# A decoder layer kernel: the first sequence begun one group sooner, first values ahead of next queries and keys, a layer0 part ahead of the sixth scores by key

## The chip, the cores and the metric

The kernel runs on one core of one Trainium2 chip. The metric is the time of one execution on the device in microseconds (us): the median of the runs, 2183.49 us before the change (three runs, 2180.5 to 2187.31).

## The reference

A decoder layer without biases in its norms, for 32 batch elements of 256 tokens of width 256, float32:

- Self-attention: 16 heads of 16, one projection to queries, keys and values with a bias, a causal mask, softmax, an output projection with a bias; then x = layernorm(x + result).
- Cross-attention onto a context of 77 tokens per element: 16 heads of 64, no mask, no biases; the context's keys and values don't depend on x; then x = layernorm(x + result).
- A feed-forward network with weights of +1 and -1: the first layer works on x and -x side by side (256 to 1024), relu and doubling, the second 1024 to 1024, relu and doubling, the third 1024 to 256, each with a scalar factor; then x = layernorm(x + result).

## The kernel before, in words

Five instruction streams are written out by hand, one for each engine (SyncE, called SP, issues the DMAs), and tied together by counting semaphores. Each engine works its own list in order, so the position of a call in a list is a decision.

**Numbers in two parts.** Most matmuls hold float32 data as a high part (rounded to the type that TensorE takes at speed) and a low part (the rest), and add three products: high x high, high x low, low x high. ScalarE writes the high part from PSUM, VectorE then the low part. So a step that feeds on a transposed input waits for ScalarE and then for VectorE. The feed-forward network does the same with two products in float16, since its weights are exact.

**First phase (lines 1521 to 1550 on TensorE).** The keys and the values (already multiplied by the output projection) of all 32 contexts are made and saved to DRAM. The contexts are taken as 22 tiles of 112 rows in six groups, g = 0 to 5; for each group there are eight steps j. In a step TensorE makes the values of block j (`context_values`, L1168), the value outputs of the step before (`value_outputs`, L1185) and the keys of block j (`context_keys`, L1154). ScalarE and VectorE copy them out (`keys_out` L568; `value_outputs_out`, L585 on ScalarE for one half, L820 on VectorE for the other, two buffers by turns), and SP saves them (`save_value_outputs` L307, two DMAs, and `save_keys` L297). The transposes of the next group's context (`ctx_transposes`, L1140) stand at the end of step j = 1. Between the steps of groups 4 and 5 lies the start of batch element 0: its input is loaded (SP, at (4, 1), L442), transposed (4, 2), made into queries (4, 3), keys (4, 4) and values (4, 5); SP lays the queries and keys out for the scores with DMAs (`query_stacks_begin` at (4, 5), `query_stacks_end` at (4, 6), `key_stacks` at (4, 7)); from (5, 2) TensorE makes scores by query for the row maxima (`scores_by_query`, L1269 and L1270), which wait for the stacks.

**Main part.** `attention(i, f, g)` is one pass: the attention of element i, the feed-forward network of the element before it (f = i - 1; layer0 and layer1) and the last layer of the one before that (g = i - 2; layer2), woven together, and the start of element i + 1. Passes 0 and 1 and the last, 31, stand outside the loop; 2 to 30 are a loop. The diff touches the middle of the pass on TensorE:

- `transposed_inputs(i + 1)` and `transposed_x2(f)` (L1193): transposes into PSUM; ScalarE copies each out high (L595, L731), VectorE low (L867, L1024).
- `queries_keys(i + 1, 0)`: the queries of the next element, 12 matmuls (L1204), wait for the transposed input, high and low. ScalarE takes them out with the bias (L601). `queries_keys(i + 1, 1)`: the keys, likewise.
- `values(i, g)`: probabilities times values for four heads of element i, 16 matmuls with 32 output columns each (L1296). They wait for GpSimd's causal mask on the probabilities (L505). After values(i, 1) ScalarE copies the output (`self_output`, L658), and two DMAs repack it.
- `scores_by_key(i, n)`: the scores of two heads, four matmuls (L1281) into one of two pairs of PSUM banks. From n = 2 they wait until ScalarE has made probabilities n - 2 from the pair (`self_probs`, L653).
- `layer0(f, m)` (`filler0`): four matmuls (L1228).

ScalarE's list in this stretch: probabilities 0 to 2, negated maximum, transposed x, probabilities 3, transposed x2, queries (two), output copy 0, probabilities 4, 5, 6, keys (two), probabilities 7, relu.

**Tail.** After pass 31 the network of the last element runs alone: layer0 into four banks of its own (`LAST_BANKS`: 0, 1, 4, 5), layer1 by quarters (`layer1_until`, L1245 and L1246), layer2. VectorE makes the low part after each relu (L845). In the loop a layer1 quarter q < 4 waits for three or four of these, since layer0 there uses banks 0 and 1 by turns.

Of the kernel before, what the change touches and what calls it, by code (L numbers as in the profile page):

```python
# [20 lines left out]
def nth(i, per, k):  # L21

    return i * per + k


def decoder_layer(nc, x, ctx, w_qkv, b_qkv, w_proj, b_proj, w_q, w_k, w_v, w_o, k0, k1, k2, s0, s1, s2, out):
    B, S, D = x.shape
# [6 lines left out]
    TB = S // P  # L34
    NP = H // 2
    KX = w_q.shape[1] // P
    KF = F // P
# [15 lines left out]
    with ExitStack() as stack:  # L53
# [228 lines left out]
        def _(sp):  # L282
# [150 lines left out]
            for g in range(NG):  # L433
                for j in range(KX):
                    if j:
                        save_value_outputs(g, j - 1)
                    elif g:
                        save_value_outputs(g - 1, KX - 1)
                    save_keys(g, j)
                    if (g, j) == (4, 1):  # L440
                        sp.wait_ge(w_bin, 4)
                        sp.dma_start(x_in[:], x[0].rearrange("(b p) d -> p b d", p=P)).then_inc(x_loaded, 16)  # L442
                    if (g, j) == (4, 5):
                        sp.wait_ge(zero_saved, 16)
                        query_stacks_begin(0)
                    if (g, j) == (4, 6):
                        query_stacks_end(0)
                    if (g, j) == (4, 7):
                        key_stacks(0)
                    if (g, j) == (5, 6):  # L450
                        stack_max(0, 0)
                if g + 2 < NG:
                    load_ctx(g + 2)
                if g == 0:
                    sp.wait_ge(w_low[3], 4)
                    sp.dma_start(stage_q, w_q.rearrange("(k p) n -> p k n", p=P)).then_inc(w_in[4], 16)
                if g == 1:
                    sp.wait_ge(w_low[4], 4)
                    sp.dma_start(kb0, k0.rearrange("(k p) n -> p k n", p=P)).then_inc(kb_in[0], 16)
                    sp.dma_start(kb2, k2.rearrange("(k p) n -> p k n", p=P)).then_inc(kb_in[0], 16)  # L460
                if g == 2:
                    sp.wait_ge(w_bin, 2)
                    sp.dma_start(kb1, k1.rearrange("(k p) n -> p k n", p=P)).then_inc(kb_in[1], 16)
# [76 lines left out]
        def _(act):  # L540
# [196 lines left out]
            for g in range(NG):  # L737
                for j in range(KX):
                    values_high(g, j)
                    if j:  # L740
                        value_outputs_out(g, j - 1)
                    elif g:
                        value_outputs_out(g - 1, KX - 1)
                    keys_out(g, j)
                    if j == 1 and g + 1 < NG:
                        ctx_high(g + 1)
                    if (g, j) == (4, 2):
                        transposed_x(0, 0)
                    if (g, j) == (4, 3):
                        act.wait_ge(small_in, 16 * 10)  # L750
                        queries_keys(0, 0, 1)
                    if (g, j) == (4, 4):
                        queries_keys(0, 1, 0)
                    if (g, j) == (5, 6):
                        negated_max(0, 0, (0, S))
                    if g < 2 and j >= 4:
                        split_high(g + 3, j - 4)
                    if g == 0 and j == 0:
                        context_weights_high(0, 1)
                        context_weights_high(1, 1)  # L760
                        context_weights_high(2, 1)
# [14 lines left out]
        def _(dve):  # L776
# [299 lines left out]
            for g in range(NG):  # L1076
                for j in range(KX):
                    values_low(g, j)
                    if j:
                        value_outputs_out(g, j - 1)  # L1080
                    elif g:
                        value_outputs_out(g - 1, KX - 1)
                    if j == 1 and g + 1 < NG:
                        ctx_low(g + 1)
                    if (g, j) == (4, 2):
                        dve.wait_ge(const_pool, N_CONST)
                        transposed_x(0, 0)
                    if (g, j) in ((4, 3), (4, 4)):
                        for m in (2 * j - 6, 2 * j - 5):
                            queries_keys(0, m, 4 - j)  # L1090
                    if (g, j) == (4, 5):
                        self_values(0, 1)
                    if g == 5 and j >= 2 and j != 6:
                        self_max(0, j - 2 - (j > 6), 0)
                    if g < 2 and j >= 4:
                        split_low(g + 3, j - 4)
                    if (g, j) == (1, 1):
                        coefficients()
                    if (g, j) in ((2, 4), (2, 5)):
                        binary_outer(j - 4)  # L1100
                    if (g, j) in ((3, 4), (3, 5), (3, 6)):
                        binary_middle(j - 4)
                    if g == 0 and j == 0:
                        context_weights_low(0, 1)
                        context_weights_low(1, 1)
                        context_weights_low(2, 1)
# [22 lines left out]
        def _(pe):  # L1129
# [100 lines left out]
                if m % 2:  # L1230
                    last.then_inc(pe_z0, 1)

            def layer1(f, q):

                m, part = q // 4, q % 4
                u = m // 2
                if q < 4:
                    pe.wait_ge(d_r0, nth(f, 4, max(q + 1, 3)))
                if q == 8:
                    pe.wait_ge(d_r0, nth(f, 4, 4))  # L1240
                if q % 8 == 0 and u >= 2:
                    pe.wait_ge(d_r1, nth(f, 4, u - 1))
                for kk in (2 * part, 2 * part + 1):
                    dst = ps[:, u % 2, (m % 2) * S:(m % 2 + 1) * S]
                    pe.matmul(dst, w1[:, kk, m * P:(m + 1) * P], r0_h[:, kk, :], start=kk == 0, stop=False)  # L1245
                    last = pe.matmul(dst, w1[:, kk, m * P:(m + 1) * P], r0_l[:, kk, :], start=False, stop=kk == KF - 1)  # L1246
                if q % 8 == 7:
                    last.then_inc(pe_z1, 1)
# [154 lines left out]
            def attention(i, f, g, more=True):  # L1403
# [25 lines left out]
                if f is not None:  # L1429
                    if g is not None:  # L1430
                        pe.wait_ge(d_y3, nth(g, 2, 1))
                    transposed_x2(f)
                if more:
                    queries_keys(i + 1, 0)
                values(i, 0)
                values(i, 1)
                scores_by_key(i, 4)
                scores_by_key(i, 5)
                filler0(0)
                scores_by_key(i, 6)  # L1440
                filler0(1)
                if more:
                    queries_keys(i + 1, 1)
                scores_by_key(i, 7)
# [73 lines left out]
            for g in range(NG):  # L1518
                pe.wait_ge(a_ct, g + 1)
                pe.wait_ge(d_ct, g + 1)  # L1520
                for j in range(KX):
                    context_values(g, j)
                    if j:
                        value_outputs(g, j - 1)
                    elif g:
                        value_outputs(g - 1, KX - 1)
                    context_keys(g, j)
                    if j == 1 and g + 1 < NG:
                        ctx_transposes(g + 1)

                    if (g, j) == (4, 2):
                        pe.wait_ge(a_ct, NG)
                        pe.wait_ge(d_ct, NG)
                        transposed_inputs(0, 0)
                    if (g, j) == (4, 3):
                        pe.wait_ge(w_low[3], 4)
                        queries_keys(0, 0, 1)
                    if (g, j) == (4, 4):
                        queries_keys(0, 1, 0)
                    if (g, j) == (4, 5):  # L1540
                        self_values(0, 1)
                    if (g, j) == (5, 2):
                        pe.wait_ge(const_pool, N_CONST)
                        pe.wait_ge(d_v, 1)
                        pe.wait_ge(q_stacked, 112)
                        pe.wait_ge(k_stacked, 96)
                    if (g, j) == (5, 6):
                        pe.wait_ge(d_mx, 16)
                        transposed_max(0, 0, (0, S))
                    if (g, j) == (5, 7):  # L1550
                        pe.wait_ge(a_nm, 1)
                    if g == 5 and j >= 2 and j != 6:
                        scores_by_query(0, j - 2 - (j > 6), 0)
# [15 lines left out]
            pe.wait_ge(d_y3, nth(B - 2, 2, 2))  # L1569
            for m in range(KF):  # L1570
                layer0(B - 1, m, LAST_BANKS)
            layer1_until(B - 1, 0, 4 * KF)
            for blocks in (range(0, 6), range(6, KF)):
                for b in range(TB):
                    layer2(B - 1, b, blocks, 6)


# [23 lines left out]
```

## Time and profile before

| | |
|---|---|
| median of the runs | 2183.49 us (2180.5 to 2187.31, three runs) |
| profiled execution | 2188.87 us, its span 2187.2 us |
| mean granted TensorE clock | 0.991 |
| TensorE busy | 2113.9 us, 97% |
| VectorE busy | 1500.9 us, 69% |
| ScalarE busy | 1133.0 us, 52% |
| GpSimd busy | 669.5 us, 31% |

The span is the time from the first to the last instruction of the profiled execution; the execution takes a little longer. A matmul is shown from its start to a modelled end; the next one starts before that end, so busy time on TensorE is not work at its peak, and two starts are the better measure of a gap. A line "x4" merges four like instructions in a row. "[0.19 <-DVE xt_l L867]" is idle time before an instruction and what ended it.

### The profile page before, as it was taken

What the parts mean: (1) busy time and instruction counts of PE and PEld (TensorE: products, weight loads), DVE (VectorE), ACT (ScalarE), POOL (GpSimd) and SP (SyncE); (2) the same over time, 40 slices, a digit from 0 to 9 for tenths busy, and PEclk for the clock granted to TensorE, in tenths of its full rate; (3) what the DMA queues carried; (4) which work ended last, traced back from release to release, by engine and by line L of the source; (5) the groups of instructions that cost most, each with busy time, mean ns of one, the idle gap of its engine ahead of it and who ended that gap; (6) DMA issues with size and microseconds to landing.
All of it is one profiled execution on the core that took longest, in us unless ns stands there. A gap on an engine that the chain in (4) does not pass through costs nothing.

```text
span 2187.2 us, 54589 instructions
## 1 busy us (share of the span) xinstructions
PE 2113.9 (97%) x18572; PEld 1869.4 (85%) x18572; DVE 1500.9 (69%) x4647; ACT 1133.0 (52%) x2571; POOL 669.5 (31%) x751
## 2 busy tenths in 40 slices
PE   8998789999999999999999999999999999999998
PEld 7887678888888888888888888888888888888887
DVE  5554467777777777777777777777777777777764
ACT  5554445555555554555555555555555555555553
POOL 2000222333333333333333333333333333333331
PEclk9999899999999999999999999999999999999999
DMA  8997533233323333322333233333223332333310
GB/s 257 310 295 229 127 74 68 66 63 72 74 51 73 77 77 77 77 66 65 63 72 73 52 73 77 77 77 77 65 65 64 72 71 54 73 77 77 77 44 10
DMA packets 180579, 196.57 MB, mean 90 GB/s; under 512 B 50130, under 2 KB 135154, under 8 KB 180466
## 3 DMA queue, kind: packets, MB, share of 16 engines
q1 hardware_dynamic: 180532, 195.94, 38.6%
q8 instruction: 30, 0.49, 0.1%
q14 instruction: 17, 0.14, 0.0%
HBM read 69.37 MB, written 58.87 MB: 59 GB/s over the span
## 4 chain that ended last, share of the span: by engine, by line
PE 83%; ACT 6%; issue 4%; DVE 4%; DMA 1%; POOL 1%; SPq 1%; ACTq 0%; POOLq 0%; DVEq 0%
PE ps L1204 13%; PE ps L1387 11%; PE ps L1245 9%; PE ps L1246 9%; PE ps L1353 5%; PE ps L1281 5%; PE ps L1213 4%; PE ps L1296 3%; PE ps L1228 3%; PE ps L1185 3%; PE ps L1270 3%; PE ps L1154 3%; PE ps L1371 3%; PE ps L1168 2%; ACT probs L653 2%
## 5 line engine op out<-in xcount | busy, mean ns | idle before, releaser
L1245 PE MATMUL ps<-r_h,w 128*128 128x256 f16 x2048 | 461.8, 273 | 1.6 <-DVE r_l L845 1.6
L1246 PE MATMUL ps<-r_l,w 128*128 128x256 f16 x2048 | 460.6, 273 | 0.0
L859 DVE CUSTOM_DVE_ANT_0 junk<-ps,causal 128x128 bf16<-128x128 f32 (+1 forms) x1024 | 331.3, 356 | 125.8 <-PE ps L1270 114.9
L505 POOL TENSOR_SCALAR_AFFINE_SELECT probs<-probs 128x512 f32<-128x512 f32 x256 | 163.0, 637 | 459.7 <-ACT probs L653 455.3
L528 POOL TENSOR_TENSOR rstd<-var_eps,minus_half 128x2 f32<-128x2 f32 x96 | 66.7, 694 | 671.1 <-DVE var_eps L834 671.1
L628 ACT ACTIVATE p2r<-ps,low 128x77 f32<-128x77 f32 x1024 | 242.1, 338 | 44.0 <-DVE low L898 43.2
L519 POOL TENSOR_TENSOR p<-p2r,inv 128x308 f32<-128x308 f32 x256 | 201.1, 786 | 197.2 <-DVE inv L909 193.5
L1387 PE MATMUL ps<-vo_h,p2t 128*128 128x256 f32 (+1 forms) x1280 | 239.3, 290 | 8.0 <-DVE p2t L916 8.0
L1245 PEld LDWEIGHTS ps<-r_h,w 128*128 128x128 f16 x2048 | 200.2, 98 | 35.7 <-issue 9.5
L591 ACT ACTIVATE r_h<-ps 128x512 f16<-128x512 f32 x256 | 148.8, 597 | 154.3 <-PE ps L1246 139.2
L845 DVE SCALAR_TENSOR_TENSOR r_l<-ps,r_h 128x512 f16<-128x512 f32 x256 | 172.9, 687 | 75.3 <-ACT r_h L591 75.2
L1246 PEld LDWEIGHTS ps<-r_l,w 128*128 128x128 f16 x2048 | 200.4, 98 | 22.4
L653 ACT ACTIVATE probs<-ps 128x768 f32<-128x768 f32 x256 | 200.4, 810 | 33.5 <-PE ps L1281 25.6
L1387 PEld LDWEIGHTS ps<-vo_h,p2t 128*128 128x128 f32 (+1 forms) x1280 | 187.7, 190 | 20.5 <-issue 16.5
L513 POOL TENSOR_TENSOR vo_l<-vo,vo_h 128x1024 fp32r<-128x1024 f32 (+1 forms) x96 | 190.7, 2014 | 29.8 <-DVE x L839 29.8
L1281 PE MATMUL ps<-q_st,k_bd 128*128 128x256 f32 x1024 | 166.9, 295 | 4.6 <-DMA q_st<-neg_max 2.5
L1353 PE MATMUL ps<-k_bd,q 128*128 128x154 f32 x1024 | 158.4, 297 | 3.2 <-ACT p2r L628 0.5
L637 ACT ACTIVATE p2t<-ps 128x512 fp32r<-128x512 f32 (+1 forms) x192 | 98.5, 530 | 121.3 <-PE ps L1371 121.3
L916 DVE TENSOR_TENSOR p2t<-ps,p2t 128x512 fp32r<-128x512 f32 (+1 forms) x192 | 112.6, 600 | 67.1 <-ACT p2t L637 67.0
L1353 PEld LDWEIGHTS ps<-k_bd,q 128*128 128x128 f32 x1024 | 141.5, 189 | 13.5 <-ACT p2r L628 12.0
L1281 PEld LDWEIGHTS ps<-q_st,k_bd 128*128 128x128 f32 x1024 | 134.0, 189 | 21.9 <-ACT probs L653 10.9
L898 DVE TENSOR_REDUCE low<-ps 128x4 f32<-128x308 f32 x256 | 120.9, 472 | 36.2 <-PE ps L1353 34.5
(145 smaller groups left out, 4742.7 us busy)
## 6 DMA issues: line engine op xcount, KB each, us to landing
vo_scratch<-vo_out SPq DMA_DIRECT2D x80, 448.0 KB, 5.1
vo<-vo_scratch SPq DMA_DIRECT2D x64, 512.0 KB
q_st<-p2t SPq DMA_DIRECT2D x192, 128.0 KB
k_bd<-p2t SPq DMA_DIRECT2D x192, 128.0 KB, 6.0
q<-q SPq DMA_DIRECT2D x128, 128.0 KB, 2.1
k_bd<-k_scratch SPq DMA_DIRECT2D x64, 154.0 KB, 3.6
x_in<-in_x SPq DMA_DIRECT2D x32, 256.0 KB, 2.7
out<-y SPq DMA_DIRECT2D x32, 256.0 KB, 6.4
```

The lines of the kernel that those rows point to most:

```text
L513: pool.tensor_tensor(vo_l[0:rows, n0:n1, :], vo[0:rows, n0:n1, :], vo_h[0:rows, n0:n1, :].bitcast(F32), ALU.subtract).then_inc(g_vo, 1)
L519: pool.tensor_tensor(unit_probs(t), raw, inv.unsqueeze(3).to_broadcast([P, TB, 2, SK]), ALU.mult)\
L628: last = act.activation(p2r[:, t % 4, j, :], ps[:, score_bank(t), j * SK:(j + 1) * SK], ACT.Exp, bias=low2[:, t, j:j + 1], scale=-1.0)
L653: act.activation(pr[:, n % 4, :, :], ps[:, b:b + 2, P:512], ACT.Exp, scale=SELF_SCALE).then_inc(a_p, 1)
L845: dve.scalar_tensor_tensor(r_l[:, 2 * u:2 * u + 2, :], ps[:, bank, :].rearrange("p (a t) -> p a t", a=2), 0.0, r_h[:, 2 * u:2 * u + 2, :], ...
L859: dve.tensor_tensor_reduce(out=junk[:, e, b * P:b * P + width], in0=ps[:, bank + b, e * width:(e + 1) * width], in1=causal[:, (1 - b) * P: ...
L1204: last = pe.matmul(dst, w[:, kk, cols], a[:, kk, :], start=kk == 0 and n == 0, stop=kk == KD - 1 and n == 2)
L1245: pe.matmul(dst, w1[:, kk, m * P:(m + 1) * P], r0_h[:, kk, :], start=kk == 0, stop=False)
L1246: last = pe.matmul(dst, w1[:, kk, m * P:(m + 1) * P], r0_l[:, kk, :], start=False, stop=kk == KF - 1)
L1281: last = pe.matmul(ps[:, 4 + 2 * (n % 2) + e, (1 - kb) * S:(2 - kb) * S], k_bd[:, e, n, kb * P:(kb + 1) * P], q_st[:, n, :], start=True, s ...
L1353: last = pe.matmul(ps[:, score_bank(t), b * 2 * SK:(b + 1) * 2 * SK], q2[:, t, b * P:(b + 1) * P], k2_bd[:, t, :], start=True, stop=True)
L1387: last = pe.matmul(ps[:, 6, b * D:(b + 1) * D], p[0:rows, at, b * P:(b + 1) * P], w[0:rows, at, :], start=g == 0 and n == 0 and k == 0 and ...
```

## The change

Three rearrangements and one wait. (1) In group 4 of the first phase the transposes of group 5 move from step 1 to step 0, and everything of element 0 moves one step (the diff's "group") earlier: its load on SP, its transposes, queries, keys, values and stacks, on all engines. (2) In each pass `values(i, 0)` goes in front of `queries_keys(i + 1, 0)`. (3) In each pass `layer0(f, 1)` goes in front of `scores_by_key(i, 6)`. (4) In the tail the first three quarters of layer1 wait only for the low parts that they read; layer2 there is written out in the order it had. Other engines' lists are unchanged in the main part.

```diff
--- before.py
+++ after.py
@@ -437,15 +437,15 @@
                     elif g:
                         save_value_outputs(g - 1, KX - 1)
                     save_keys(g, j)
-                    if (g, j) == (4, 1):
+                    if (g, j) == (4, 0):
                         sp.wait_ge(w_bin, 4)
                         sp.dma_start(x_in[:], x[0].rearrange("(b p) d -> p b d", p=P)).then_inc(x_loaded, 16)
-                    if (g, j) == (4, 5):
+                    if (g, j) == (4, 4):
                         sp.wait_ge(zero_saved, 16)
                         query_stacks_begin(0)
+                    if (g, j) == (4, 5):
+                        query_stacks_end(0)
                     if (g, j) == (4, 6):
-                        query_stacks_end(0)
-                    if (g, j) == (4, 7):
                         key_stacks(0)
                     if (g, j) == (5, 6):
                         stack_max(0, 0)
@@ -742,14 +742,14 @@
                     elif g:
                         value_outputs_out(g - 1, KX - 1)
                     keys_out(g, j)
-                    if j == 1 and g + 1 < NG:
+                    if j == (0 if g == 4 else 1) and g + 1 < NG:
                         ctx_high(g + 1)
+                    if (g, j) == (4, 1):
+                        transposed_x(0, 0)
                     if (g, j) == (4, 2):
-                        transposed_x(0, 0)
-                    if (g, j) == (4, 3):
                         act.wait_ge(small_in, 16 * 10)
                         queries_keys(0, 0, 1)
-                    if (g, j) == (4, 4):
+                    if (g, j) == (4, 3):
                         queries_keys(0, 1, 0)
                     if (g, j) == (5, 6):
                         negated_max(0, 0, (0, S))
@@ -1080,15 +1080,15 @@
                         value_outputs_out(g, j - 1)
                     elif g:
                         value_outputs_out(g - 1, KX - 1)
-                    if j == 1 and g + 1 < NG:
+                    if j == (0 if g == 4 else 1) and g + 1 < NG:
                         ctx_low(g + 1)
-                    if (g, j) == (4, 2):
+                    if (g, j) == (4, 1):
                         dve.wait_ge(const_pool, N_CONST)
                         transposed_x(0, 0)
-                    if (g, j) in ((4, 3), (4, 4)):
-                        for m in (2 * j - 6, 2 * j - 5):
-                            queries_keys(0, m, 4 - j)
-                    if (g, j) == (4, 5):
+                    if (g, j) in ((4, 2), (4, 3)):
+                        for m in (2 * j - 4, 2 * j - 3):
+                            queries_keys(0, m, 3 - j)
+                    if (g, j) == (4, 4):
                         self_values(0, 1)
                     if g == 5 and j >= 2 and j != 6:
                         self_max(0, j - 2 - (j > 6), 0)
@@ -1230,12 +1230,12 @@
                 if m % 2:
                     last.then_inc(pe_z0, 1)
 
-            def layer1(f, q):
+            def layer1(f, q, last_banks=False):
 
                 m, part = q // 4, q % 4
                 u = m // 2
                 if q < 4:
-                    pe.wait_ge(d_r0, nth(f, 4, max(q + 1, 3)))
+                    pe.wait_ge(d_r0, nth(f, 4, q + 1 if last_banks else max(q + 1, 3)))
                 if q == 8:
                     pe.wait_ge(d_r0, nth(f, 4, 4))
                 if q % 8 == 0 and u >= 2:
@@ -1430,15 +1430,15 @@
                     if g is not None:
                         pe.wait_ge(d_y3, nth(g, 2, 1))
                     transposed_x2(f)
+                values(i, 0)
                 if more:
                     queries_keys(i + 1, 0)
-                values(i, 0)
                 values(i, 1)
                 scores_by_key(i, 4)
                 scores_by_key(i, 5)
                 filler0(0)
+                filler0(1)
                 scores_by_key(i, 6)
-                filler0(1)
                 if more:
                     queries_keys(i + 1, 1)
                 scores_by_key(i, 7)
@@ -1525,19 +1525,19 @@
                     elif g:
                         value_outputs(g - 1, KX - 1)
                     context_keys(g, j)
-                    if j == 1 and g + 1 < NG:
+                    if j == (0 if g == 4 else 1) and g + 1 < NG:
                         ctx_transposes(g + 1)
 
-                    if (g, j) == (4, 2):
+                    if (g, j) == (4, 1):
                         pe.wait_ge(a_ct, NG)
                         pe.wait_ge(d_ct, NG)
                         transposed_inputs(0, 0)
-                    if (g, j) == (4, 3):
+                    if (g, j) == (4, 2):
                         pe.wait_ge(w_low[3], 4)
                         queries_keys(0, 0, 1)
+                    if (g, j) == (4, 3):
+                        queries_keys(0, 1, 0)
                     if (g, j) == (4, 4):
-                        queries_keys(0, 1, 0)
-                    if (g, j) == (4, 5):
                         self_values(0, 1)
                     if (g, j) == (5, 2):
                         pe.wait_ge(const_pool, N_CONST)
@@ -1569,10 +1569,12 @@
             pe.wait_ge(d_y3, nth(B - 2, 2, 2))
             for m in range(KF):
                 layer0(B - 1, m, LAST_BANKS)
-            layer1_until(B - 1, 0, 4 * KF)
-            for blocks in (range(0, 6), range(6, KF)):
-                for b in range(TB):
-                    layer2(B - 1, b, blocks, 6)
+            for q in range(4 * KF):
+                layer1(B - 1, q, last_banks=True)
+            layer2(B - 1, 0, range(0, 6), 6)
+            layer2(B - 1, 1, range(0, 6), 6)
+            layer2(B - 1, 0, range(6, KF), 6)
+            layer2(B - 1, 1, range(6, KF), 6)
 
 
 # ---- launch: one core; inputs and outputs as the reference has them ----
```

## Rows read from the trace of the kernel before

**Rows 1.** The page: engine, busy us (share of span) and instructions of each.

```profile
...
PE 2113.9 (97%) x18572; PEld 1869.4 (85%) x18572; DVE 1500.9 (69%) x4647; ACT 1133.0 (52%) x2571; POOL 669.5 (31%) x751
...
```

**Rows 2.** TensorE's waits, whole span: who for whom, us in total, times, longest.

```profile
...
PE ps L1296 <- POOL probs L505: 9.4, 31, 1.2
...
PE ps L1204 <- DVE xt_l L867: 7.8, 31, 1.5
...
```

**Rows 3.** TensorE, one loop pass: start, length, line, operation, count, idle before.

```profile
...
1023.09 0.60 PE L1193 MATMUL ps<-ident,x 128*128 128x128 f32 x4
1023.89 0.48 PE L1204 MATMUL ps<-xt_h,wqkv_h 128*128 128x256 f32 x2 [0.19 <-DVE xt_l L867]
...
1025.15 0.40 PE L1204 MATMUL ps<-xt_l,wqkv_h 128*128 128x256 f32 x2
1025.47 1.51 PE L1296 MATMUL ps<-probs,v 128*32 128x256 f32 x32
1026.91 1.21 PE L1281 MATMUL ps<-q_st,k_bd 128*128 128x256 f32 x8
1027.97 0.39 PE L1228 MATMUL ps<-x2t_h,w 128*128 128x256 f16 x2
1028.20 0.38 PE L1228 MATMUL ps<-x2t_l,w 128*128 128x256 f16 x2
1028.63 0.74 PE L1281 MATMUL ps<-q_st,k_bd 128*128 128x256 f32 x4
...
1029.44 0.38 PE L1228 MATMUL ps<-x2t_l,w 128*128 128x256 f16 x2
1029.58 0.49 PE L1204 MATMUL ps<-xt_h,wqkv_h 128*128 128x256 f32 x2
...
1033.66 0.86 PE L1296 MATMUL ps<-probs,v 128*32 128x256 f32 x16 [0.28 <-POOL probs L505]
1034.45 0.39 PE L1228 MATMUL ps<-x2t_h,w 128*128 128x256 f16 x2
...
```

**Rows 4.** ScalarE in the same pass.

```profile
...
1025.58 0.84 ACT L601 ACTIVATE p2t<-ps,bias_qk 128x256 fp32r<-128x256 f32 x2 [1.25 <-PE ps L1204]
1027.05 0.60 ACT L658 ACTIVATE q<-ps 128x512 f32<-128x512 f32 x1 [0.63 <-PE ps L1296]
1027.76 2.46 ACT L653 ACTIVATE probs<-ps 128x768 f32<-128x768 f32 x3
...
```

**Rows 5.** TensorE in the first phase, 156.9 to 204.6 us.

```profile
...
157.04 0.47 PE L1154 MATMUL ps<-ct_l,wk_h 128*128 128x336 f32 x2
157.35 0.47 PE L1168 MATMUL ps<-ct_h,wv_h 128*128 128x336 f32 x2
...
161.82 0.79 PE L1140 MATMUL ps<-ident,c_in 112*128 112x112 f32 x6 [1.02 <-DMA c_in<-in_ctx]
...
168.96 0.63 PE L1193 MATMUL ps<-ident,x_in 128*128 128x128 f32 x4 [3.05 <-DMA x_in<-in_x]
...
199.19 0.37 PE L1185 MATMUL ps<-wo_h,v2t_h 64*112 64x256 f32 x2
...
204.39 0.36 PE L1269 MATMUL ps<-k_bd,q_st 128*128 128x256 f32 x1 [2.76 <-DMA k_bd<-p2t]
...
```

**Rows 6.** SyncE's DMA queue, first phase: start, length of issuing, line, transfer.

```profile
...
159.14 1.97 SPq L297 DMA_DIRECT2D k_scratch<-k_out  x1
...
164.92 0.89 SPq L442 DMA_DIRECT2D x_in<-in_x  x1
...
```

**Rows 7.** ScalarE in the first phase, 174 to 208 us.

```profile
...
205.15 1.02 ACT L585 ACTIVATE vo_out<-ps 112x1024 f32<-112x1024 f32 x1 [5.40 <-DMA vo_scratch<-vo_out]
...
```

**Rows 8.** Busy time by engine (instructions), TensorE's granted clock, DMA share, GB/s.

```profile
...
170.00:174.00 4.00, 4.00 (x27) 3.54 (x26) 1.89 (x3) 1.69 (x3) 0.27 (x1) 0.57 0.12 40
...
```

**Rows 9.** TensorE in the tail, 2160 to 2165 us.

```profile
...
2163.38 0.28 PE L1245 MATMUL ps<-r_h,w 128*128 128x256 f16 x1 [1.11 <-DVE r_l L845]
...
```

**Rows 10.** VectorE in the tail, same stretch.

```profile
...
2161.44 2.48 DVE L845 SCALAR_TENSOR_TENSOR r_l<-ps,r_h 128x512 f16<-128x512 f32 x4
```

## Prediction

> **What bounds the kernel now.** I read the page first: TensorE is busy for 97% of the span and the next engine for 69% [rows 1], so a change pays only where TensorE stands still or is made to do more. Then the table of who waited for whom on TensorE: two waits recur 31 times each, once per batch element that has a successor, the queries of the next element on VectorE's low half of its transposed input (7.8 us in all) and the values on GpSimd's masked probabilities (9.4 us) [rows 2]. Then I read one pass of the main loop in order of time on TensorE and ScalarE [rows 3, 4], since that table counts idle time from the modelled ends of pipelined matmuls and so understates a gap between starts. Last came the first phase [rows 5 to 8] and the tail [rows 9, 10].
>
> **Part 1, values(i, 0) in front of queries_keys(i+1, 0).** Four transposes start at 1023.09 and end, as modelled, at 1023.69 [rows 3]. The next instruction may start 0.16 before such an end (a pair that starts at 157.04 ends at 157.51, the next starts at 157.35) [rows 5], so at 1023.53. The queries start at 1023.89, released by VectorE's low half [rows 3]. The gap is 0.36 us. The 16 matmuls of values(i, 0) need probabilities 0 and 1 and the negated maximum, all made before the stretch shown, so they can fill it, and when they have run (1024.4, below) the low half is there. What it costs is a second excursion into 32-column matmuls. 32 of them take 1.44 (1025.47 to 1026.91) and 16 take 0.79 (1033.66 to 1034.45): two halves apart cost 2 x 0.79 - 1.44 = 0.14 more. The step into them took 0.32 (1025.15 to 1025.47) where a pair of the queries' matmuls takes about 0.24: 0.09 more [rows 3]. Net gain 0.36 - 0.14 - 0.09 = 0.13, and scores_by_key(i, 4) starts at 1026.78 instead of 1026.91.
>
> A rule speaks against this part. The Trainium skill, "TensorEngine Tiling (Array Packing)", "Tiling Modes", "Key Properties", says that changing the tiling mode drains the engine. The rows agree that a change costs something, but at 0.09 in and 0.14 out. What a full drain at each of them would make of the sum is the second rival, worked out there from rows.
>
> **Part 2, layer0 part 1 in front of scores_by_key(i, 6).** Today the second pair of layer0 part 0 starts at 1028.20; a pair takes 0.23 (1027.97 to 1028.20), or 0.14 where an f32 matmul follows (1029.44 to 1029.58), so the scores could start at 1028.34 to 1028.43. They start at 1028.63: a gap of 0.20 to 0.29, taken as 0.25. It is the wait for probabilities 4, which ScalarE starts at 1027.76 (three of them in 2.46, so 0.82 each) and ends at 1028.58 [rows 3, 4]. Moved in front, the layer0 part covers that. Besides, one change of kind goes: eight scores and the step to f16 take 1.06 (1026.91 to 1027.97), four and the step take 0.81 - 0.23 = 0.58 (1028.63 to 1029.44 less one pair), so four alone take 0.48 and the step 0.10; in the new order the scores go straight on to queries_keys(i+1, 1). Gain 0.35.
>
> **Do the other engines keep up?** The queries start 0.54 later (1023.53 + 0.09 + 0.79 = 1024.41, rounded up to 1024.43). ScalarE begins their eviction 1.69 after their start (1025.58 - 1023.89), so at 1026.12, until 1026.96; the first output copy is ready at the same moment (values(i, 1) ends there) and runs 0.60 to 1027.57; probabilities 4 then start near 1027.65 and end at 1028.47. Scores 6 are reached at 1026.78 + 1.06 + 0.23 x 3 + 0.14 = 1028.67. The margin is 0.2, thin but positive. From queries_keys(i+1, 1) to values(i, 3) it is 4.08 today (1029.58 to 1033.66) [rows 3, 4], through ScalarE's eviction, probabilities 7 and GpSimd. That chain moves as a whole, so the wait of values on GpSimd stays (about 0.3 by the table), and the gain ahead of it passes through. GpSimd's queue holds only the masks there and VectorE's reciprocal starts no later than today, so I find nothing else late.
>
> Per pass 0.13 + 0.35 = 0.48, taken as 0.47. Bounds: 0.1 if scores 6 waits again and only part 1 counts; 0.71 if the split cost nothing. Passes 1 to 30 have it (pass 0 waits for a DMA behind, the last has no next queries): 30 x 0.47 = **14.1 us**, bounds 3 to 21.
>
> **Part 3, the first element one group sooner.** On TensorE this moves the transposes of the last context group, and everything of x[0], one step earlier. Two stalls stand there: 1.02 for the context's load (161.82) and 3.05 for x (168.96); then 2.76 for the key stacks (204.39) [rows 5]. These too are counted from modelled ends; between possible starts each is 0.16 longer. The load of x moves on SP past one pair of value saves and one key save: it is issued when the save at 159.14 ends (161.11) instead of at 164.92, lands 4.0 later at most (164.92 to 168.96), near 165 [rows 5, 6], and TensorE, which then comes to x only after 161.82 and a step of 3.3, doesn't wait for it. But the context's load doesn't move. Its transposes are reached a step sooner, when the step from 157.35 began, and still can't run before 161.82: the stall between starts is 161.82 - 157.35 = 4.47. The two of today are 1.18 + 3.21 = 4.39. So one long stall for two: +0.08. The slow stretch behind it (granted clock 0.57 from 170 to 174, so mostly at 1.2 GHz of 2.4, after the idle time at 168.96) [rows 8] comes once either way.
>
> At the key stacks I expect no gain either. The stacks move one step forward on SP's queue with all that is behind them. Today the value saves that stand behind them on SP go out late, and ScalarE's eviction into the buffer that they empty waited 5.40 us, to 205.15 [rows 7]; TensorE did not feel it, since it stood at the key stacks until 204.39. With the stacks a step earlier (3.3 us by the step above: 157.35 to 161.82 less the 1.18), the key wait goes, but the same late save holds the eviction of the step before, to 205.15 - 3.29 = 201.86, and it takes 1.02. The value outputs that need this bank stand at 199.19 today [rows 5], so TensorE stalls 202.9 - 199.2 = 3.7. Against today's 2.92 that is 0.8 more, with an equal slow stretch. Part 3 in sum: **+1.0 us**. Bounds: -4.6 if the save is in time (2.92, and 1.7 for a slow stretch: 4 us at 0.57 lose 4 x 0.43, [rows 8]); +4 if the longer stalls bring a second slow stretch each.
>
> **Part 4, the tail.** The last layer1 begins at 2163.38, after the third of VectorE's four evictions, which started at 2161.44 and take 0.62 each [rows 9, 10]. Now the first quarter needs one, the second two, and so on. The fourth quarter needs the fourth, done at 2163.92, where today it starts at 2163.38 + 3 x 0.45 = 2164.73 (four f16 matmuls at half of the pair's 0.23). **-0.75 us**, bounds 0 and -1.1. The layer2 loop written out keeps its order: nothing.
>
> **The sum.** -14.1 + 1.0 - 0.75 = -13.9 us. The profiled execution took 2188.87 (its span of 2187.2 and 1.67 around it), so 2175.0 in its own terms. It was 5.4 above the median of the runs, 2183.49; as the terms are differences I take them from the median: **2169.6 us**.
>
> **Rivals.**
> *The key-stack wait goes and nothing takes its place* (the save is in time). For it: the DMA wait on the key stacks is the only one that TensorE shows there. Against it: the 5.40 on ScalarE. Part 3 is then -4.6 and the time 2164.0.
> *Each change of the array's shape costs a full drain.* A pair of 0.40, half of whose 0.24 between starts is 0.12, holds matmuls of 0.28. If at each change the engine first ran empty and then began anew, a change would cost about such a length, two per pass 0.56 for the 0.23 above [rows 3]. Per pass 0.36 - 0.56 + 0.35 = 0.15, in sum 4.5 + 0.75 - 1.0 = 4.2: 2179.3. Against it: the steps seen. The rule of the Trainium skill, "TensorEngine Tiling (Array Packing)", "Key Properties", would have it so.
> *Slower: ScalarE's queue carries the delay.* The queries' eviction stands in front of the output copy and of probabilities 4. If these end after TensorE reaches scores 6, that is more than 0.2 later than worked out, the second queries, probabilities 7, the mask and values(i, 3) are all late. If the 0.54 comes through in whole and the 0.36 gap is not got back, 30 x 0.54 = +16, and part 3's 1.0: near 2200. Against it: the margin, and that the output copy comes sooner in the new order.
> *It doesn't do what it says:* scores 6 still wait and values(i, 0) only fills its gap: 30 x 0.1, about 2181.
>
> **How the numbers follow.** Forecast 0.55, first rival 0.20, drain 0.10, no effect 0.08, ScalarE 0.07. What a measurement of this kernel tells from no change is about 0.3%, 6.6 us. The forecast and the first rival are beyond it; the drain and no effect within, though each could come out just beyond: faster 0.77, same 0.15, slower 0.08. The range takes in the first rival and the drain: 2160 to 2180.
>
> **What would show it.** In a pass of the loop after: no idle time ahead of queries_keys(i+1, 0) and of scores 6, still some 0.3 ahead of values(i, 3), a pass shorter by 0.4 to 0.5 between two like instructions. In the first phase: no wait for x, one of about 4 us for the context's load, no wait for the key stacks but one of some 3.5 us for a value save. It is wrong if scores 6 still follow probabilities 4 at once, or if the loop's pass keeps its length.

## The result, and the profile after

The changed kernel takes 2175.01 us (median of 17 runs, 2171.95 to 2179.11), the kernel before 2184.6 beside it (17 runs, 2180.21 to 2187.31). The ratio is 0.9957, with a 95% interval of 0.9949 to 0.9964: faster by 9.4 us, between 7.9 and 11.1. The forecast was 2169.6, faster by 13.9. So it is faster, inside the range, and some 4.5 us of the forecast gain are missing.

The profiled executions say something else at first sight: 2188.87 before and 2172.59 after, a difference of 16.3. The profiled execution of before lay above all 17 runs timed here. So the two differences have to be kept apart.

The page's line of engines after the change (busy time, share of the span, instructions), against [rows 1]:

```profile
PE 2108.3 (97%) x18572; PEld 1867.6 (86%) x18572; DVE 1501.3 (69%) x4647; ACT 1133.7 (52%) x2571; POOL 671.7 (31%) x751
```

The same instructions run, in less time; that TensorE is the bound hasn't changed. TensorE's waits over the whole span (who for whom, us in total, times, longest), against [rows 2]:

```profile
PE ps L1296 <- POOL probs L505: 10.0, 32, 1.2
...
PE ps L1140 <- DMA c_in<-in_ctx: 7.0, 2, 4.5
...
PE ps L1185 <- ACT vo_out L585: 3.4, 1, 3.4
...
PE ps L1193 <- DMA x_in<-in_x: 0.8, 1, 0.8
```

The 31 waits of the queries on VectorE's low half (7.8 us) are gone from the table, and so is the wait for the key stacks. The values' wait on GpSimd is still there. The wait of the value outputs (L1185) for ScalarE's eviction is new. Of the two waits for a context load, one (4.5) is at the start of the kernel and old, the other belongs to group 5.

One loop pass on TensorE (start, length, line, operation, count, idle time before), against [rows 3]:

```profile
1015.66 0.60 PE L1193 MATMUL ps<-ident,x 128*128 128x128 f32 x4
1016.19 0.86 PE L1296 MATMUL ps<-probs,v 128*32 128x256 f32 x16
1016.98 0.51 PE L1204 MATMUL ps<-xt_h,wqkv_h 128*128 128x256 f32 x2
...
1018.26 0.40 PE L1204 MATMUL ps<-xt_l,wqkv_h 128*128 128x256 f32 x2
1018.58 0.86 PE L1296 MATMUL ps<-probs,v 128*32 128x256 f32 x16
1019.37 1.22 PE L1281 MATMUL ps<-q_st,k_bd 128*128 128x256 f32 x8
...
1021.10 0.38 PE L1228 MATMUL ps<-x2t_l,w 128*128 128x256 f16 x2
1021.23 0.71 PE L1281 MATMUL ps<-q_st,k_bd 128*128 128x256 f32 x4
1021.78 0.40 PE L1204 MATMUL ps<-xt_h,wqkv_h 128*128 128x256 f32 x2
...
1025.79 0.86 PE L1296 MATMUL ps<-probs,v 128*32 128x256 f32 x16 [0.29 <-POOL probs L505]
```

Count from the start of the four transposes in each kernel. Scores 4 come 3.71 behind it (before 1026.91 - 1023.09 = 3.82), the next keys (`queries_keys(i + 1, 1)`) 6.12 (before 6.49), the last values 10.13 (before 10.57). So 0.11 is won up to scores 4, 0.37 up to the keys and 0.44 up to the last values. From one pass to the next (median over the loop, between the starts of like transposes) it is 59.70 after and 60.16 before: 0.46.

ScalarE in the same pass, against [rows 4]:

```profile
1018.69 0.84 ACT L601 ACTIVATE p2t<-ps,bias_qk 128x256 fp32r<-128x256 f32 x2 [1.80 <-PE ps L1204]
1019.51 0.60 ACT L658 ACTIVATE q<-ps 128x512 f32<-128x512 f32 x1
1020.23 1.51 ACT L653 ACTIVATE probs<-ps 128x768 f32<-128x768 f32 x2
```

The eviction of the queries starts 3.03 after the transposes, the output copy 3.85, probabilities 4 at 4.57, so they end near 5.38 (one of them takes 0.81); TensorE starts scores 6 at 5.57. The thin margin of 0.2 exists, and it held.

The first phase on TensorE, against [rows 5]:

```profile
158.80 0.80 PE L1140 MATMUL ps<-ident,c_in 112*128 112x112 f32 x6 [2.52 <-DMA c_in<-in_ctx]
...
163.69 0.63 PE L1193 MATMUL ps<-ident,x_in 128*128 128x128 f32 x4 [0.80 <-DMA x_in<-in_x]
...
199.16 0.56 PE L1185 MATMUL ps<-wo_h,v2t_h 64*112 64x256 f32 x2 [3.39 <-ACT vo_out L585]
...
203.20 0.41 PE L1269 MATMUL ps<-k_bd,q_st 128*128 128x256 f32 x1
```

The first scores (203.20) no longer wait for the key stacks. Instead the value outputs ahead of them wait 3.39 for ScalarE, whose own row says for what, against [rows 7]:

```profile
197.99 1.02 ACT L585 ACTIVATE vo_out<-ps 112x1024 f32<-112x1024 f32 x1 [5.02 <-DMA vo_scratch<-vo_out]
```

And SyncE's queue shows why that save is late, against [rows 6]: six copies for the key stacks stand in front of it (3.10 for four and 1.23 for two). The two buffers are used by turns, so the eviction at 197.99 needs the one that ScalarE had filled by 187.87, two evictions earlier. The save of that one could be issued only at 192.68, and the buffer was free at 197.99.

```profile
188.26 3.10 SPq L364 DMA_DIRECT2D k_bd<-p2t  x4
191.41 1.23 SPq L368 DMA_DIRECT2D k_bd<-p2t  x2
192.68 1.13 SPq L307 DMA_DIRECT2D vo_scratch<-vo_out  x2
```

Last the tail on TensorE, against [rows 9]: each quarter of layer1 starts as soon as its own input is there.

```profile
2146.33 0.38 PE L1228 MATMUL ps<-x2t_l,w 128*128 128x256 f16 x2
2146.63 0.28 PE L1245 MATMUL ps<-r_h,w 128*128 128x256 f16 x1
...
2147.22 0.28 PE L1245 MATMUL ps<-r_h,w 128*128 128x256 f16 x1
...
2148.42 0.28 PE L1245 MATMUL ps<-r_h,w 128*128 128x256 f16 x1
...
2148.86 0.27 PE L1245 MATMUL ps<-r_h,w 128*128 128x256 f16 x1
```

From the last pair of layer0 to the fifth quarter it is 2148.86 - 2146.33 = 2.53. Before it was 3.25 (2161.89 to 2165.14). Gain 0.72.

### The profile page after: what moved, and what is told of

It is laid out like the page before. It is cut to its first block, busy times and chain, and to the rows that moved or that the text cites. A ratio compares the mean times of both kernels' runs of the same rounds, so it can differ in the third digit from the quotient of the medians.

```text
span 2170.9 us, 54589 instructions
## 1 busy us (share of the span) xinstructions
PE 2108.3 (97%) x18572; PEld 1867.6 (86%) x18572; DVE 1501.3 (69%) x4647; ACT 1133.7 (52%) x2571; POOL 671.7 (31%) x751
## 4 chain that ended last, share of the span: by engine, by line
PE 86%; ACT 4%; issue 3%; DVE 3%; DMA 2%; POOL 1%; SPq 1%; POOLq 0%; ACTq 0%; DVEq 0%
PE ps L1204 13%; PE ps L1387 11%; PE ps L1245 9%; PE ps L1246 9%; PE ps L1353 5%; PE ps L1281 5%; PE ps L1213 4%; PE ps L1228 4%; PE ps L1296 3%; PE ps L1185 3%; PE ps L1270 3%; PE ps L1371 3%; PE ps L1256 3%; PE ps L1154 3%; PE ps L1257 2%
## 5 line engine op out<-in xcount | busy, mean ns | idle before, releaser
L528 POOL TENSOR_TENSOR rstd<-var_eps,minus_half 128x2 f32<-128x2 f32 x96 | 66.8, 696 | 670.2 <-DVE var_eps L834 670.2
L628 ACT ACTIVATE p2r<-ps,low 128x77 f32<-128x77 f32 x1024 | 243.1, 340 | 43.5 <-DVE low L898 42.8
```

Source lines behind the costliest of these rows:

```text
L628: last = act.activation(p2r[:, t % 4, j, :], ps[:, score_bank(t), j * SK:(j + 1) * SK], ACT.Exp, bias=low2[:, t, j:j + 1], scale=-1.0)
```

## The experiments

**One part alone, or two.** The first four kernels are the kernel before with some of the parts in it; they ran on one chip beside 23 runs of the kernel before (median 2185.61). The question: does the loop give what was reckoned, and does the first phase take it back?

*Values first (part 1 alone):*

```
-                if more: queries_keys(i + 1, 0)
                 values(i, 0)
+                if more: queries_keys(i + 1, 0)
                 values(i, 1)
```

> values(i, 0) in front of the next queries, nothing else. By the prediction's working the gap of 0.36 ahead of the queries goes and a second excursion into 32-column matmuls costs 0.23; what ScalarE's wait ahead of scores 6 leaves is 0.1 to 0.13 per pass: a pass of 60.03 to 60.06 us, 3 to 4 us in all. By the drain rival (0.56 for the excursion) the pass gets 0.2 longer, +6 us. If the two parts of the loop need each other, this one alone gains nothing: scores 6 wait longer by what the queries gave back.

Measured: 2183.33 (12 runs), ratio 0.9984 [0.9973, 0.9996]. A pass takes 60.04, 0.12 less than before; 30 x 0.12 = 3.6 us, and the interval reaches from 0.9 to 5.9. Had each change of the array's shape cost a full drain, a pass would have grown by 0.56 - 0.36 = 0.20 and the kernel by 6 us. It didn't.

*Layer0 first (part 2 alone):*

```
                 filler0(0)
-                scores_by_key(i, 6)
                 filler0(1)
+                scores_by_key(i, 6)
```

> layer0 part 1 in front of scores 6, nothing else. By the prediction's working 0.35 per pass (0.25 of wait and 0.10 for one change of kind less), a pass of 59.81, about -10.5 us. Rival: the wait of scores 6 is short and later scores 6 hold up probabilities 6 and 7 and the mask behind, so that values(i, 3) wait longer: a gain of 0.1 per pass or less, -3 us.

Measured: 2174.2 (6 runs), 0.9944 [0.9929, 0.9959]. A pass takes 59.80: 0.36 less.

*Both loop parts, without the first phase and the tail:*

> Both moves in the loop, first phase and tail as before. Theory A: the pass is 59.70 in every execution, so about -13.8 us (ratio 0.9937), more than the whole change gained by the medians (-9.6); the first phase then costs some 4 us in a typical execution. Theory B: a typical execution gains less per pass than the two profiles show, and the loop's moves alone give the whole -9.6 (ratio 0.9956).

Measured: 2171.59 (6 runs), 0.9929 [0.9915, 0.9943], which is 14.0 us by the medians and 15.5 by the ratio. A pass takes 59.68: 0.48 less, the sum of the two. With less of the change in it, this kernel gains more than the whole change does (0.9957 [0.9949, 0.9964]).

*The first phase alone (part 3), the loop and the tail as before:*

```
-                    if (g, j) == (4, 6):
+                    if (g, j) == (4, 5):
                         query_stacks_end(0)
-                    if (g, j) == (4, 7):
+                    if (g, j) == (4, 6):
                         key_stacks(0)
... (and the loads, transposes, queries and keys likewise)
```

> Element 0 one step sooner in the first phase, loop and tail as before. Theory A: about +4 us (ratio 1.002), from longer stalls or a second slow stretch; theory B: 0 to +1 us. The rival in which the key-stack wait goes and nothing takes its place: -4.6 us. In the profile: no wait on the key stacks, one of 3 to 4 us of the value outputs on ScalarE's eviction.

Measured: 2189.83 (12 runs), 1.0014 [1.0005, 1.0023]: slower by 3.1 us, between 1.1 and 5.0 (4.2 by the medians). Its two stalls, with start, length and idle time before, are those of the whole change:

```profile
159.45 0.80 PE L1140 MATMUL ps<-ident,c_in 112*128 112x112 f32 x6 [3.72 <-DMA c_in<-in_ctx]
...
200.65 0.38 PE L1185 MATMUL ps<-wo_h,v2t_h 64*112 64x256 f32 x2 [3.73 <-ACT vo_out L585]
```

So the loop gives what was reckoned, and part 3 costs more than the 1.0 of the forecast, though the interval only just leaves 1.0 out.

**Taking the new stalls away.** The other four kernels start from the whole change and ran beside 11 runs of the kernel before (median 2184.34). If the stall of the value outputs comes from the six stack copies in front of the saves, spreading these copies over SyncE's queue has to end it.

*Key stacks in three portions, the value saves between them:*

```
+                    if (g, j) == (4, 7):
+                        key_stacks_high(0, 1)
                     save_keys(g, j)
...
                     if (g, j) == (4, 6):
-                        key_stacks(0)
+                        key_stacks_high(0, 0)
+                    if (g, j) == (4, 7):
+                        key_stacks_low(0)
```

> The whole change, and on SP the six key-stack DMAs of element 0 spread: two at (4, 6), two behind the value saves of (4, 7), two behind the key save there. Theory C (part 3 costs what it does because the value saves of a step queue behind six stack DMAs): ScalarE's eviction at (5, 1) waits 1.7 us instead of 5, TensorE's 3.4 us wait of the value outputs on it shrinks to under 1 and the slow stretch behind goes: 3 to 5 us less than the whole change, ratio about 0.994. Rival D (the DMA engines are full there whatever the order): the wait stays at 3 us or more, or a wait on the key stacks of the same length comes in its place; ratio 0.9957 as for the whole change.

Measured: 2170.98 (6 runs), 0.9933 [0.9918, 0.9948], against 0.9957 for the whole change. TensorE's waits there (lines are shifted by 12):

```profile
PE ps L1197 <- ACT vo_out L597: 0.6, 1, 0.6
PE ps L1281 <- DMA k_bd<-p2t: 0.5, 1, 0.5
```

Where the whole change waits 3.39, this kernel waits 0.6 and then 0.5. That shows what made the stall: nothing but the order on one queue was touched.

*The loads of the last context group and of x some steps sooner (behind the key saves of steps (3, 3) and (3, 7)):*

```
+                    if (g, j) == (3, 3):
+                        load_ctx(5)
-                    if (g, j) == (4, 0):
+                    if (g, j) == (3, 7):
                         sp.wait_ge(w_bin, 4)
                         sp.dma_start(x_in[:], ...)
...
-                if g + 2 < NG:
+                if g + 2 < NG - 1:
                     load_ctx(g + 2)
```

> The whole change, and on SP the load of the last context group at (3, 3) instead of behind group 3, and that of x[0] at (3, 7) instead of (4, 0). If the first stall is only the loads' place in SP's queue, the 2.5 to 4.4 us ahead of the last context transposes and the 0.8 ahead of x go: about -3.5 us against the whole change, ratio 0.994. Rival: the DMA engines are full in this stretch, the loads delay the saves by their own length and the wait turns up at the evictions: no gain.

Measured: 2169.22 (6 runs), 0.9928 [0.9913, 0.9943], against 0.9957 for the whole change: 6.3 us, more than the 3.5 expected. No wait for the context is left in the first phase beyond its start, and the one for x is 0.2; the stall at the value outputs is still there, as it should be:

```profile
PE ps L1187 <- ACT vo_out L587: 3.5, 1, 3.5
...
PE ps L1195 <- DMA x_in<-in_x: 0.2, 1, 0.2
```

*The wait that the change leaves in the loop:* the last values wait for probabilities 7, which ScalarE makes behind the eviction of the next keys. On TensorE scores 7 go in front of these keys, and layer0 part 2 in front of scores 7; ScalarE makes probabilities 7 and the first relu ahead of its eviction of the keys, and VectorE follows.

```
                 scores_by_key(i, 6)
-                if more: queries_keys(i + 1, 1)
-                scores_by_key(i, 7)
                 filler0(2)
+                scores_by_key(i, 7)
+                if more: queries_keys(i + 1, 1)
                 filler0(3)
```

> The whole change, and in each pass layer0 part 2 and scores 7 in front of the next keys, so that probabilities 7 and their mask don't wait behind the eviction of the keys (ScalarE: probabilities 7, relu 0, keys, relu 1; VectorE: low relu 0 in front of the keys' low parts). If values(i, 3) still wait only for the chain through the keys' eviction, probabilities 7 and the mask, as the profile after the change has it (0.28 in modelled idle time, 0.4 between starts), that wait goes: a pass of 59.3 to 59.4 instead of 59.70, -9 to -12 us, ratio about 0.991. Rival: the low relu parts come late and layer0 part 4 waits for them: a pass of 59.7 or more.

Measured: 2156.89 (5 runs), 0.988 [0.9862, 0.9897]. A pass takes 59.23, 0.47 less than after, where 0.3 to 0.4 was expected. TensorE's waits from 330 to 2060 us, first after the change, then here:

```profile
PE ps L1296 <- POOL probs L505: 8.3, 29, 0.3
PE ps L1387 <- DVE p2t L916: 5.6, 29, 0.2
```

```profile
PE ps L1389 <- DVE p2t L917: 5.8, 30, 0.2
```

The table had 0.29 for each of the 29 waits, and 0.47 went. TensorE's rows from the third group of values (`values(i, 2)`) to the layer0 behind the last one show why, first after the change, then here:

```profile
1024.64 0.86 PE L1296 MATMUL ps<-probs,v 128*32 128x256 f32 x16
1025.79 0.86 PE L1296 MATMUL ps<-probs,v 128*32 128x256 f32 x16 [0.29 <-POOL probs L505]
1026.58 0.39 PE L1228 MATMUL ps<-x2t_h,w 128*128 128x256 f16 x2
```

```profile
1013.89 1.51 PE L1298 MATMUL ps<-probs,v 128*32 128x256 f32 x32
1015.34 0.39 PE L1230 MATMUL ps<-x2t_h,w 128*128 128x256 f16 x2
```

It was 1.94 and is 1.45. Sixteen of these matmuls take 0.79, so the gap between possible starts was 1.15 - 0.79 = 0.36, and the rest, 0.13, is the price of the two halves standing apart, which the prediction read as 0.14. Of these 0.49 the pass keeps 0.47.

*All three together:*

> The three of this batch together on the whole change. If they add up: 3 to 5 us, 3.5 us and 9 to 12 us less than the whole change, ratio 0.986 to 0.988. If the two stalls of the first phase are one and the same shortage of DMA time, the first two don't add and it is 0.990.

Measured: 2147.5 (5 runs), 0.9838 [0.982, 0.9857]. It beats both kernels: 36.8 us under the kernel before, by the medians. The three gains add up: by the ratios 0.9957 - 0.0024 - 0.0029 - 0.0077 = 0.9827, inside its interval.

## Why the prediction was right and where it missed

**Part 1 held.** Predicted 0.13 per pass; the pass of the first experiment shows 0.12. The price of a second excursion into 32-column matmuls was read from rows at 0.23, and the net gain bears it out. The Trainium skill, "TensorEngine Tiling (Array Packing)", "Tiling Modes", "Key Properties", says that changing the mode drains the engine; if it does, the drain costs here no more than the 0.23 of both changes, since 0.56 would have made part 1 a loss.

**Part 2 held.** Predicted 0.35; measured 0.36. Both together: predicted 0.48, measured 0.48 alone and 0.46 in the whole change. Between the x_in transposes of elements 1 and 31 in the profiles, 30 passes, it is 1811.68 before and 1797.93 after, so 13.75 less; predicted was 14.1.

**The other engines kept up, as worked out.** ScalarE's three steps were predicted at 3.03, 3.88 and 4.56 after the transposes, and stand at 3.03, 3.85 and 4.57. The rival of ScalarE's queue falls with it.

**The tail held**: 0.72 measured, 0.75 predicted. The two times that the prediction gives are 0.81 apart (2164.73 and 2163.92), and it gives no reason for taking 0.75.

**Part 3 failed in its size.** Its signs were right: no wait for the key stacks (0.3 is left with part 3 alone), a stall of the value outputs instead (predicted 3.7; measured 3.39, 3.73 in the experiment with part 3 alone, 3.5 and 3.6 in two more kernels), behind the same late save. Two small signs were off: a wait of 0.80 for x was left where none was expected, since TensorE had x only 5.6 after its load was issued (158.13 to 163.69) where 4.0 at most was reckoned, and the context's wait was 2.52 and 3.72 where about 4 was. What it costs in time shows in TensorE's starts of the first phase, from the step (4, 0) to the step (5, 2), and from there to the transposes of the maxima (L1331), in us. The wait is the longest of the second stretch, and the clock the lowest granted in a 4 us slice behind that wait:

```
kernel                     order  to (5,2)  behind it  wait  clock
before                     old     44.48     22.33     2.76  0.74
values first               old     44.61     22.29     2.7   0.74
layer0 first               old     42.56     20.57     2.0   1.00
both loop parts            old     42.52     20.53     1.8   1.00
after                      new     42.21     24.12     3.39  0.56
first phase alone          new     43.91     23.12     3.73  0.67
last scores                new     42.85     23.87     3.6   0.50
loads sooner               new     38.86     24.24     3.48  0.50
key stacks in portions     new     44.66     19.30     0.6   1.00
all three                  new     39.52     19.49     1.0   1.00
```

The first half was predicted at +0.08: the four profiles of the old order take 43.5 on average, the four with the new order's loads (all new ones but the two with loads sooner) 43.4. Both scatter by 2 us with the loads. The slow stretch that was to come behind the first stall either way (0.57 from 170 to 174 before) is not in the profile after, where the granted clock is 1.00 from 162 to 178. The step that failed is the second half, "against today's 2.92 that is 0.8 more, with an equal slow stretch". The old order takes 22.3 in two profiles and 20.55 in two, the new 23.1 to 24.2 in all four kernels that have the stall: 0.8 to 1.9 more than in the profile on which the sum was made, and 2.5 to 3.7 more than in the other two. On average it is 21.4 and 23.8: 2.4 more, where 0.8 was reckoned. Half of that is the wait itself (2.3 and 3.55 on average). The other half goes with the slow stretch, which is not equal: with the old order it came in two profiles of four, behind the new stall in all four, and in three of these it is longer:

```profile
198.00:202.00 4.00, 2.84 (x20) 2.62 (x21) 1.74 (x3) 2.72 (x4) 0.00 (x0) 0.59 0.97 333
202.00:206.00 4.00, 4.00 (x20) 3.57 (x20) 1.39 (x9) 0.72 (x2) 0.00 (x0) 0.56 0.85 274
```

In these two slices after the change (slice, its length, busy time of the engines, granted clock, DMA share, GB/s) the granted clock is 0.59 and 0.56, mostly at 1.2 GHz of 2.4. In the kernel before, the slices behind its key-stack wait show 0.83 and 0.74:

```profile
202.00:206.00 4.00, 1.61 (x6) 1.55 (x7) 0.21 (x1) 0.85 (x1) 0.00 (x0) 0.83 1.05 327
206.00:210.00 4.00, 4.00 (x30) 3.46 (x30) 2.70 (x11) 2.18 (x5) 0.00 (x0) 0.74 0.99 350
```

By the prediction's own measure that is 4 x (0.17 + 0.26) = 1.7 us of lost clock before and 4 x (0.41 + 0.44) = 3.4 after, at most. With part 3 alone it is 4 x (0.10 + 0.33) = 1.7, no more than before:

```profile
198.00:202.00 4.00, 1.35 (x17) 1.38 (x18) 1.20 (x2) 1.85 (x4) 0.00 (x0) 0.90 1.00 365
202.00:206.00 4.00, 4.00 (x23) 3.50 (x22) 1.56 (x8) 1.44 (x3) 0.00 (x0) 0.67 0.97 296
```

And with both loop parts alone, an execution of the old order, slices behind its key-stack wait show none:

```profile
202.00:206.00 4.00, 3.65 (x34) 3.29 (x34) 3.24 (x16) 2.36 (x5) 0.00 (x0) 1.00 0.99 324
206.00:210.00 4.00, 4.00 (x39) 3.61 (x40) 2.79 (x14) 2.22 (x4) 0.00 (x0) 1.00 0.88 271
```

The Trainium skill, "TensorE: Matmul & The Clock Gate", "HAM oscillation — how this bites in real kernels", says that a wait for a DMA can bring the clock down, so that the work behind it starts at half speed. The rows agree, with both outcomes in one phase: 0.56 behind the stall of 3.39, and 1.00 behind a wait of 1.8.

So the profile of before was an execution on the long side of the old first phase (66.8 from (4, 0) to the maxima, like 66.9 with values first, against 63.1 in two others). A sum made against it, and then taken off the median of all runs, counts the old waits too dear. Part 3's own measurement gives +3.1 [1.1, 5.0] by the ratio and +4.2 by the medians, instead of +1.0. By the medians that is most of what is missing, and the parts make -14.0 + 4.2 - 0.7 = -10.5, against -9.6 for the whole change. By the ratios the loop's -15.5 (12.5 to 18.6), part 3's +3.1 and the tail's -0.7 make -13.1, against -9.4 [-11.1, -7.9]; the intervals of the terms allow for the difference of 3.7, and no run here settles it. Other stretches scatter as well: the start up to (4, 0) takes 149.8 to 153.9 in the ten profiles. The profiled execution after lies 2.4 below its own median; its wait for the first negated maxima is short (1.5, against 3.1 to 4.4 in six others), but it is 0.9 in the long profile of before, so what made that execution short is not shown. That the prediction's 2175.0 in terms of the profiled execution is the measured median, 2175.01, is chance: a base 4.3 above the median of its runs hides the 4.5 of missing gain.

**The first rival fell, but its place was right.** It had the save in time and part 3 at -4.6. Made so by hand, with the stacks in portions, the stretch behind (5, 2) takes 19.30, 4.8 less than after the change, and the kernel 0.9933 for 0.9957: 5 us. Against the old order's 20.5 to 22.3 it is 1.2 to 3.0 less, so -4.6 would have been too much.

What stays open: why the same old order waits 2.8 for its key stacks in some executions and 1.8 in others. The 16 DMA engines are busy then (a share of 0.75 to 1.05 in the 4 us slices from 186 to 206 before, 0.98 to 1.05 with both loop parts), but no run varied that alone.

## What to carry to other kernels

Read a gap from start to start, and price each queue that a moved step passes: a DMA that is issued sooner on SyncE makes everything behind it later, and the next waiter gets the delay (here 3.39 us, and 0.6 once the copies were spread). A loop of 30 like passes can be reckoned from one profile to a few us, but a first phase full of DMA waits can't: look at several executions before pricing a wait there. After a wait goes, look at the next one in the same chain; scores 7 in front of the next keys gave another 0.47 per pass.

## What was not expected of the hardware

The same instructions of the first phase, from (4, 0) to the maxima, take 63.1 or 66.8 us on TensorE from one execution to the next, by waits that differ by about 1 us each and by a granted clock that falls behind some of them and not behind others. Removing 2.3 us of waiting (3.39, against 0.6 and 0.5) was worth 4.8 us, as the slow stretch (0.59 and 0.56) went with it.
